# Reordering VectorE and ScalarE work in the conditioning and the first ternary MLP of a four-layer kernel

## The chip, the cores and the metric

The kernel runs on the 8 cores of one Trainium2 chip. Cores 0 to 3 work on the first of two sequences, cores 4 to 7 on the second; each core computes the first three layers for the whole of its sequence and the last layer for its own quarter of the rows. The cores exchange no data. The metric is the device time of the slowest core in microseconds (us), lower being better.

Engines are named as in the profile: PE (TensorE matmuls), PEld (TensorE weight loads), DVE (VectorE), ACT (ScalarE), POOL (GpSimd), SP (SyncE, which here only issues DMAs). Each engine runs its own queue of instructions in order and waits on semaphores that others raise.

## What is computed

Four layers follow one another, of which the change touches the first. Of that layer this matters:

```python
def _act_quant(x):                      # per row
    scale = 127.0 / jnp.clip(jnp.max(jnp.abs(x), axis=-1, keepdims=True), 1e-05)
    return jnp.clip(jnp.round(x * scale), -128, 127) / scale

def _weight_quant(w):                   # ternary, one scale per matrix
    scale = 1.0 / jnp.clip(jnp.mean(jnp.abs(w)), 1e-05)
    return jnp.clip(jnp.round(w * scale), -1, 1) / scale

def _bitlinear(x, w, nw, b=None):       # y = quantized(rms-normed x * nw) @ ternary(w).T + b
    ...

def _hgrn_mlp(x, wg, ng, wd, nd):
    y = _bitlinear(x, wg, ng)
    gate, y = jnp.split(y, 2, axis=-1)
    return _bitlinear(jax.nn.silu(gate) * y, wd, nd)

cc = jax.nn.silu(c)                     # conditioning: one row of 256
h = _bitlinear(cc, wa0, na0)
h = _hgrn_mlp(h, wa1, na1, wa2, na2)
h = _bitlinear(h, wa3, na3, ba3)
h = _rmsnorm(h, wr, 1e-06)
params = _bitlinear(h, wa4, na4, ba4)   # wa4 is 1536 x 1536
s_msa, sc_msa, g_msa, s_mlp, sc_mlp, g_mlp = jnp.split(params, 6, axis=1)
mx = _layernorm(x) * (1 + sc_msa[:, None, :]) + s_msa[:, None, :]
...                                     # the HGRN mixer: gates, scan, output
mlp_in = _layernorm(x) * (1 + sc_mlp[:, None, :]) + s_mlp[:, None, :]
x = x + g_mlp[:, None, :] * _hgrn_mlp(mlp_in, wm1, nm1, wm2, nm2)
```

## The kernel before

The program is a chain of blocks; each ends in a barrier of all engines. In order: conditioning (`condition`), HGRN gates, HGRN scan, the first ternary MLP (`ternary_mlp`, layer 0), then layers 1 to 3 with their attentions and MLPs; layer 2 calls `ternary_mlp` once more, without gating. Within a block the order of every engine's work is written out by hand; there is no scheduler.

**Conditioning.** The row c goes through five ternary products. The last matrix, wa4, comes as six pieces of 128 x 3072. Its mean magnitude is added up in shares: ACT takes most of it (`big_sum`, L384), DVE a sixth of the last piece (L727). PE adds the shares over the partitions (L457), DVE forms the scale (L730 to L732). Then DVE scales and shifts five pieces (`big_shift`, L571) and ACT turns each into its sign (`big_signs`, L393); the sixth piece is taken by DVE as two comparisons (`side`, L575). PE multiplies each piece as soon as it is ready (L502), and DVE writes the parameters (L653). In ACT's queue two sums over the HGRN output and MLP weights (L441) stand ahead of the signs. DVE also computes the layer norm's statistics of the eight row tiles of x: `x_sums` (L667, one per tile) and `x_statistics` (L672, L674); POOL takes a power of the result (L363). The sums of tiles 0 and 1 stand in wa3's chain, those of 2 and 3 behind `wa4_moments`, those of 4 to 7 and the statistics behind `wa4_ints`, ahead of L727. `gate_sums` (L679) are three sums over the gates' weights.

**First ternary MLP.** The 1024 rows of a core are 8 tiles of 128 in two chunks of four. A chunk is normed, filmed, weighted (POOL, L1774) and quantized (DVE, `row_quantize`: maximum L1663, then L1666 to L1675) before PE turns it and ACT reads it back as integers (L1903). Chunk 0 was quantized in the block before. For each tile PE makes two halves of the product with the up weights (L1869); ACT applies SiLU to the one (`activate`, L1932) and DVE multiplies it with the other (`hidden_row`, L1689, the tile product). POOL weights that (L1819), ACT adds up its squares (`sum_squares`, L1947), POOL takes the root (L1824, L1825). Two tiles later DVE finds the maximum (L1699) and the scale (L1706 to L1716), ACT rounds (L1958), PE turns (L1843), ACT reads, and PE multiplies with the down weights (L1879); DVE (L1727) and POOL (L1794) add the result to x.

Chunk 1's quantization needs ACT's sums of its squares (`row_sums`, L1916) and a power of POOL on those (L1779). Two other jobs are placed in the first iterations: ACT converts layer 1's qkv weights to bf16 (`high_weights`, L1963), and DVE subtracts that from the original, which leaves the low part (L1750, 128 x 1536, for which it waits on the conversion). PE's product for a tile waits for the tile product before it, since both use the same PSUM banks, and the first half waits for the activation before it.

## Time and profile before

| | us |
|---|---|
| median of 3 runs | 912.53 (912.44 to 913.51) |
| profiled execution, device time | 914.83 |
| its span, slowest core (core 7) | 913.3 |
| spans of the eight cores | 900.4 to 913.3 |
| busy in the span: PE / DVE / ACT / POOL | 687.1 / 660.8 / 538.5 / 257.0 |

On core 7 the conditioning lies between 0 and about 81 us, the first ternary MLP between 192 and 255. A row of a timeline gives start, duration, engine, line of the kernel, operation, the tiles written and read with their shapes, and how many instructions are merged; the bracket at its end is the time for which the engine stood idle before it, and what ended that. Shares of the whole span are averages over stages with different limits; the rows of one stage, engine beside engine, show what waits there.

### The profile page before, as it was taken

The numbers are of one execution on the slowest core, as the hardware profiler recorded it, in microseconds if no ns is written. First come the engines' busy times: TensorE is split into PE (matmuls) and PEld (weight loads), VectorE is DVE, ScalarE is ACT, GpSimd is POOL, SyncE is SP. The second block draws the span as 40 slices with busy tenths as digits, with TensorE's granted clock in tenths as the row PEclk, the third lists the DMA queues.
The fourth block names the chain that finished last, engine by engine and source line by source line (L and its number), as shares of the span: only waits on it lengthen the run. The fifth ranks groups of instructions, "written<-read, shape, count | busy, mean of one in ns | idle before, by whom it ended". The sixth has DMA issues, their size and how long they took to land. (4 is left out here: it accounts for less than half of the span.)

```text
span 913.3 us, 16961 instructions; the slowest of 8 cores (900.4 to 913.3 us)
## 1 busy us (share of the span) xinstructions
PE 687.1 (75%) x5329; PEld 352.6 (39%) x5329; DVE 660.8 (72%) x1374; ACT 538.5 (59%) x685; POOL 257.0 (28%) x246
## 2 busy tenths in 40 slices
PE   1226773345779999999975878899999998386776
PEld 0113432213545433333342566543333335154464
DVE  3568948777776999999327467699999944787532
ACT  4877871146744598777853623457777785254422
POOL 1113226446634004000003923400720000544433
PEclk9657696567979999999997997999999999677897
DMA  8995000040033101000003003210100000301000
GB/s 247 335 308 173 38 1 1 1 147 4 1 121 95 36 2 37 2 2 2 2 2 149 1 14 135 79 36 1 37 2 2 2 2 2 149 1 41 1 1 13
DMA packets 18614, 50.80 MB, mean 56 GB/s; under 512 B 3920, under 2 KB 10973, under 8 KB 15966
## 3 DMA queue, kind: packets, MB, share of 16 engines
q1 hardware_dynamic: 18520, 49.70, 16.5%
q8 instruction: 47, 0.77, 0.3%
q14 instruction: 39, 0.32, 0.1%
q10 hardware_dynamic: 8, 0.00, 0.0%
HBM read 45.16 MB, written 4.47 MB: 54 GB/s over the span
## 5 line engine op out<-in xcount | busy, mean ns | idle before, releaser
L2914 ACT ACTIVATE arena<-ps 128x1024 f32<-128x1024 f32 x256 | 247.9, 1022 | 74.0 <-PE ps L2768 73.2
L2862 DVE TENSOR_REDUCE arena<-ps 128x1 f32<-128x512 f32 x448 | 275.8, 682 | 9.5 <-PE ps L2738 7.3
L2784 PE MATMUL ps<-arena 128*32 128x256 f32 x2048 | 158.6, 390 | 3.3 <-issue 1.2
L2738 PE MATMUL ps<-arena 48*128 48x512 bf16 x480 | 150.4, 380 | 1.1 <-DVE arena L2859 0.8
L2768 PE MATMUL ps<-arena 49*128 49x512 bf16 x512 | 114.7, 381 | 4.8 <-ACT arena L2914 4.7
L2738 PEld LDWEIGHTS ps<-arena 48*128 48x128 bf16 x480 | 40.7, 93 | 122.6 <-issue 118.2
L2067 POOL TENSOR_TENSOR arena<-arena,neghalf 128x4 f32<-128x4 f32 (+1 forms) x12 | 16.9, 1405 | 238.5 <-DVE arena L2033 130.5
L163 ACT ACT_TABLE_LOAD x15 | 19.2, 1283 | 98.6 <-PEq L3000 22.4
L2201 PE MATMUL ps<-arena,w 128*128 128x512 bf16 (+1 forms) x244 | 62.2, 420 | 13.7 <-DVE arena L2193 13.5
L2784 PEld LDWEIGHTS ps<-arena 128*32 128x32 f32 x2048 | 43.4, 108 | 69.2 <-issue 63.8
L1455 PE MATMUL ps<-ident,arena 128*128 128x128 f32 x108 | 20.7, 352 | 49.1 <-DVE arena L1350 18.3
L2700 POOL COPY arena<-arena 128x64 f32<-128x64 f32 x64 | 11.6, 236 | 159.7 <-PE ps L2784 159.4
L1843 PE MATMUL ps<-ident,arena 128*128 128x128 f32 x160 | 27.3, 327 | 34.2 <-PEq L3000 9.6
L2201 PE MATMUL ps<-w,arena 128*128 128x256 bf16 x380 | 45.0, 279 | 3.8 <-DVE arena L2340 1.5
L2201 PEld LDWEIGHTS ps<-arena,w 128*128 128x128 bf16 x244 | 27.1, 113 | 45.3 <-issue 29.5
L158 PE MATMUL ps<-ident 128*128 128x128 f32 x345 | 42.3, 281 | 1.8 <-PEq L2654 1.2
L1869 PE MATMUL ps<-w,arena 128*128 128x512 bf16 x96 | 32.0, 484 | 13.8 <-DVE arena L1689 9.5
L2201 PEld LDWEIGHTS ps<-w,arena 128*128 128x128 bf16 x380 | 37.7, 100 | 10.4 <-issue 4.9
L158 PEld LDWEIGHTS ps<-ident 128*128 128x128 f32 x345 | 40.0, 146 | 4.0 <-issue 3.7
L2768 PEld LDWEIGHTS ps<-arena 49*128 49x128 bf16 x512 | 30.1, 93 | 28.1 <-issue 22.5
L2880 DVE RECIPROCAL arena<-ps 128x16 f32<-128x16 f32 x16 | 4.0, 249 | 49.6 <-PE ps L2793 49.6
L1843 PEld LDWEIGHTS ps<-ident,arena 128*128 128x128 f32 x160 | 22.8, 171 | 42.0 <-issue 41.6
(392 smaller groups left out, 1217.0 us busy)
## 6 DMA issues: line engine op xcount, KB each, us to landing
arena<-in_ada_w SPq DMA_DIRECT2D x6, 1536.0 KB, 22.8
arena<-in_w SPq DMA_DIRECT2D x9, 1024.0 KB, 10.8
arena<-qk SPq DMA_DIRECT2D x72, 64.0 KB, 2.3
qk<-arena SPq DMA_DIRECT2D x16, 256.0 KB, 2.2
arena<-in_cond_w SPq DMA_DIRECT2D x1, 3584.0 KB, 14.0
arena<-in_w SPq DMA_DIRECT2D x3, 768.0 KB, 7.1
arena<-in_ada_w SPq DMA_DIRECT2D x1, 1792.0 KB, 10.4
arena<-in_w SPq DMA_DIRECT2D x7, 256.0 KB, 18.8
```

Source lines behind the costliest of these rows:

```text
L158: nc.tensor.transpose(m.ps[:, bank * BANK:bank * BANK + P], m.ident[:, :], m.ident[:, :])
L163: m.act_chain.link(act, nc.scalar.activation(m.first_act[:, :], m.ones[:, 0:1], function))
L1455: mm = nc.tensor.transpose(m.ps[:, bank + t * P:bank + (t + 1) * P], src[:, t, k * P:(k + 1) * P], m.ident[:, :])
L1843: mm = nc.tensor.transpose(m.ps[:, bank + t * P:bank + (t + 1) * P], src[:, t, :], m.ident[:, :])
L1869: mm = nc.tensor.matmul(m.ps[:, base + j * BANK:base + (j + 1) * BANK], ints[:, c % 2, k, t * P:(t + 1) * P], w_up[:, k, cols], start=(k = ...
L2067: pool.tensor_tensor(rstd[:, c % 2, 0:n], ve[:, c % 2, 0:n], m.neghalf[:, 0:n], ALU.pow).then_inc(rstd_ready.sem, 1)
L2201: mm = nc.tensor.matmul(out, lhs, rhs, start=(j == 0), stop=(j == n - 1))
L2738: return nc.tensor.matmul(m.ps[:, bank:bank + BANK], q_st[rows, s, j // 2, q * P:(q + 1) * P], k_st[rows, s, j // 2, half * BANK:(half + 1 ...
L2768: mm = nc.tensor.matmul(m.ps[:, bank:bank + BANK], k_st[rows, s, r, t * P:(t + 1) * P], q_st[rows, s, r, q * HALF:(q + 1) * HALF], start=T ...
L2784: mm = nc.tensor.matmul(m.ps[32 * j:32 * j + 32, PV_BANK + cols.start:PV_BANK + cols.stop], v_st[:, h // 2 % 2, t, j, :], prob[:, step % S ...
L2862: nc.vector.tensor_reduce(maxes[:, h % 2, col, half:half + 1], m.ps[:, bank:bank + BANK], AX.X, ALU.max).then_inc(maxed.sem, 1)
L2914: nc.scalar.activation(prob[:, step % SLOTS, 2 * r:2 * r + 2, :].rearrange("p j n -> p (j n)"), m.ps[:, (2 + 2 * r) * BANK:(4 + 2 * r) * B ...
```

## The change

It moves instructions within the queues of DVE and ACT and splits one; what is computed stays the same.

- Conditioning: the sums of tiles 4 to 7 go ahead of wa3's output, the statistics behind the second shift, the fifth shift ahead of the gate sums.
- First ternary MLP: `row_quantize` loses its maximum to a new function `largest_rows`, which stays in iteration 0; the rest of chunk 1's quantization goes to iteration 1, behind the second tile's product. ACT's squares of chunk 1 (`row_sums(1)`) go ahead of its second activation, its conversion of the qkv weights goes to the end of iteration 1. The low part of the qkv weights is made in three thirds, in iterations 3, 4 and 5.

```diff
             run("wa3", lambda: x_sums(range(2)))
             begin(dve, "wa3", "dequant")
             nc.vector.tensor_scalar(st[0:B, 7:8], st[0:B, 4:5], wmean[0:B, 3:4], 1.0 / 127, ALU.mult, ALU.mult).then_inc(row_step.sem, 1)
+            x_sums(range(4, T))
             wa3_out()
             weighted_columns()
             wa4_moments()
             x_sums(range(2, 4))
             wa4_ints()
-            x_sums(range(4, T))
-            x_statistics()
             dve.wait_ge(*wa4_in[pieces].upto(16))
...
             big_shift(0)
             big_shift(1)
+            x_statistics()
             side(above, 0.5, ALU.is_gt)
             big_shift(2)
             big_shift(3)
+            big_shift(4)
             gate_sums()
-            big_shift(4)
             side(below, -0.5, ALU.is_lt)
...
-            def row_quantize(c):
+            def largest_rows(c):
                 p = c % 2
                 dve.wait_ge(*weighted.upto(c))
                 link(nc.vector.tensor_reduce(am[:, p, :], rows_w[:, p, :, :], AX.X, ALU.max, apply_absolute_value=True))
+
+            def row_quantize(c):
+                p = c % 2
                 if gated:
                     dve.wait_ge(*rstd2_ready.upto(c))
...
                 if i == 0:
+                    largest_rows(1)
+                if i == (1 if gated else 0):
                     row_quantize(1)
-                if gated and i == 0:
+                if gated and 3 <= i < 6:
                     dve.wait_ge(*w_high.upto(1))
-                    mark(nc.vector.tensor_tensor(qkv_low, qkv_raw, qkv_high, ALU.subtract))
+                    part = slice((i - 3) * qkv_n // 3, (i - 2) * qkv_n // 3)
+                    mark(nc.vector.tensor_tensor(qkv_low[:, part], qkv_raw[:, part], qkv_high[:, part], ALU.subtract))
...
             if gated:
                 activate(0)
+                row_sums(1)
...
                 if ahead < T:
                     activate(ahead)
-                if gated and i == 0:
-                    row_sums(1)
...
-                if gated and i == 0:
+                if gated and i == 1:
                     high_weights()
```

In the changed kernel the lines below the first edit are numbered a few higher: L726 is the former L727, L1669 to L1678 the former L1666 to L1675, L1692 the former L1689, L1702 the former L1699, L1756 the former L1750, L1938 the former L1932, L1922 the former L1916, L1953 the former L1947, L1969 the former L1963.

DVE's queue in the conditioning, between the end of `wa4_ints` and the shifts, as one piece of the difference (L667 are the sums, L672 and L674 the statistics, L571 the shifts):

```order
-L667 BN_STATS arena<-X 128x6 x4
+L726 TENSOR_REDUCE arena<-arena 128x1
+L729 TENSOR_REDUCE arena<-ps 128x1
+L730 TENSOR_SCALAR arena<-arena 128x1
+L731 RECIPROCAL arena<-arena 128x1
+L571 TENSOR_SCALAR arena<-arena 128x3072 x2
 L672 BN_AGGR rows<-arena 128x2 x8
 L674 TENSOR_SCALAR arena<-rows 128x8
-L727 TENSOR_REDUCE arena<-arena 128x1
-L730 TENSOR_REDUCE arena<-ps 128x1
-L731 TENSOR_SCALAR arena<-arena 128x1
-L732 RECIPROCAL arena<-arena 128x1
```

Sums and statistics no longer stand ahead of DVE's share of the weight sum; the statistics come after two shifts.

DVE's queue at the head of the MLP's tile loop, before (`ps` is PSUM, `w` the bf16 weights):

```order
L1689 SCALAR_TENSOR_TENSOR arena<-ps,arena 128x1024
L1663 TENSOR_REDUCE arena<-arena 128x4
L1666 TENSOR_TENSOR arena<-arena 128x4
L1667 TENSOR_SCALAR arena<-arena 128x4
L1670 TENSOR_SCALAR arena<-arena,wmean 128x4
L1671 RECIPROCAL arena<-arena 128x4
L1673 TENSOR_TENSOR arena<-arena 128x4
L1675 TENSOR_SCALAR arena<-arena 128x256 x4
L1750 TENSOR_TENSOR w<-arena,w 128x1536
L1689 SCALAR_TENSOR_TENSOR arena<-ps,arena 128x1024
L1699 TENSOR_REDUCE arena<-arena 128x1
```

Quantization and low part both stand ahead of the second tile product here. The same place of DVE's queue in the changed kernel:

```order
L1663 TENSOR_REDUCE arena<-arena 128x4
L1692 SCALAR_TENSOR_TENSOR arena<-ps,arena 128x1024
L1669 TENSOR_TENSOR arena<-arena 128x4
L1670 TENSOR_SCALAR arena<-arena 128x4
L1673 TENSOR_SCALAR arena<-arena,wmean 128x4
L1674 RECIPROCAL arena<-arena 128x4
L1676 TENSOR_TENSOR arena<-arena 128x4
L1678 TENSOR_SCALAR arena<-arena 128x256 x4
L1702 TENSOR_REDUCE arena<-arena 128x1
L1692 SCALAR_TENSOR_TENSOR arena<-ps,arena 128x1024
```

The second tile product has moved from behind the quantization and the low part to ahead of both; the low part is gone from here.

DVE's queue in iteration 3, after (the same three rows stand in iterations 4 and 5):

```order
L1719 TENSOR_SCALAR arena<-arena 128x1
L1756 TENSOR_TENSOR w<-arena,w 128x512
L1702 TENSOR_REDUCE arena<-arena 128x1
L1692 SCALAR_TENSOR_TENSOR arena<-ps,arena 128x1024
L1709 TENSOR_SCALAR arena<-arena 128x1
```

A third of the low part stands between the scale of one tile and the maximum of the next.

ACT's queue at the head of the tile loop, before:

```order
L1903 ACTIVATE arena<-ps 128x512 x2
L1932 ACTIVATE arena<-ps,arena 128x1024 x2
L1916 ACTIVATE arena<-arena 128x256 x4
L1947 ACTIVATE arena<-arena 128x1024
L1963 ACTIVATE w<-arena 128x1536
L1932 ACTIVATE arena<-ps,arena 128x1024
L1947 ACTIVATE arena<-arena 128x1024
```

Squares and conversion lie between the second activation and the third here. The same place of ACT's queue in the changed kernel:

```order
L1909 ACTIVATE arena<-ps 128x512 x2
L1938 ACTIVATE arena<-ps,arena 128x1024
L1922 ACTIVATE arena<-arena 128x256 x4
L1938 ACTIVATE arena<-ps,arena 128x1024
L1953 ACTIVATE arena<-arena 128x1024
L1938 ACTIVATE arena<-ps,arena 128x1024
L1953 ACTIVATE arena<-arena 128x1024
L1969 ACTIVATE w<-arena 128x1536
```

The squares of chunk 1 (four of 128 x 256) have moved ahead of the second activation, the conversion (128 x 1536) behind the third activation and the second tile's squares.

## Rows read from the trace of the kernel before

**Rows 1.** The page's first line: span, instructions, and the spans of all cores

```profile
span 913.3 us, 16961 instructions; the slowest of 8 cores (900.4 to 913.3 us)
```

**Rows 2.** Spans of the cores: core, us from first to last instruction, mean granted TensorE clock

```profile
core 0: 913.1 us, clock 0.894
```

**Rows 3.** Timeline of DVE, core 7, conditioning: start, us, engine, line, operation, [idle before <-releaser]

```profile
49.69 0.16 DVE L610 COPY arena<-ps 128x1 f32<-128x1 f32 x1 [2.40 <-PE ps L491]
...
56.14 1.40 DVE L667 BATCH_NORM_STATS2 arena<-X 128x6 f32<-128x256 f32 x4
...
58.50 0.69 DVE L727 TENSOR_REDUCE arena<-arena 128x1 f32<-128x512 f32 x1
```

**Rows 4.** Timeline of ACT, core 7, conditioning

```profile
56.21 0.63 ACT L384 ACTIVATE w<-arena 128x512 bf16<-128x512 f32 x1
...
59.52 1.91 ACT L441 ACTIVATE w<-arena 128x2048 bf16<-128x2048 f32 x1 [1.97 <-DMA arena<-in_w]
...
62.88 2.86 ACT L393 ACTIVATE w<-arena,unshift 128x3072 bf16<-128x3072 f32 x1 [1.36 <-DVE arena L571]
```

**Rows 5.** Windows, core 7: us, PE, PEld, DVE, ACT, POOL busy, PEclk, DMA, GB/s

```profile
208.00:212.00 4.00, 0.00 (x0) 0.00 (x0) 3.86 (x7) 0.00 (x0) 0.20 (x1) 0.50 0.01 2
```

**Rows 6.** Timeline of PE, core 7, first ternary MLP

```profile
212.45 3.57 PE L1869 MATMUL ps<-w,arena 128*128 128x512 bf16 x8 [9.48 <-DVE arena L1689]
```

**Rows 7.** Timeline of DVE, core 7, first ternary MLP

```profile
205.01 2.23 DVE L1666 TENSOR_TENSOR arena<-arena 128x4 f32<-128x4 f32 x1 [3.22 <-POOL arena L1779]
...
208.31 1.14 DVE L1675 TENSOR_SCALAR arena<-arena 128x256 f32<-128x256 f32 x4
...
209.37 1.75 DVE L1750 TENSOR_TENSOR w<-arena,w 128x1536 bf16<-128x1536 f32 x1
...
212.23 1.21 DVE L1699 TENSOR_REDUCE arena<-arena 128x1 f32<-128x1024 f32 x1
...
214.63 1.28 DVE L1689 SCALAR_TENSOR_TENSOR arena<-ps,arena 128x1024 f32<-128x1024 f32 x1 [1.20 <-PE ps L1869]
...
218.97 1.28 DVE L1689 SCALAR_TENSOR_TENSOR arena<-ps,arena 128x1024 f32<-128x1024 f32 x1 [1.09 <-PE ps L1869]
...
220.88 0.20 DVE L1716 TENSOR_SCALAR arena<-arena 128x1 f32<-128x1 f32 x1
...
232.13 1.28 DVE L1689 SCALAR_TENSOR_TENSOR arena<-ps,arena 128x1024 f32<-128x1024 f32 x1 [0.50 <-ACT arena L1947]
```

**Rows 8.** Timeline of ACT, core 7, first ternary MLP

```profile
200.69 1.11 ACT L1932 ACTIVATE arena<-ps,arena 128x1024 f32<-128x1024 f32 x1 [2.30 <-PE ps L1869]
...
201.70 0.41 ACT L1916 ACTIVATE arena<-arena 128x256 bf16<-128x256 f32 x1
...
217.19 1.24 ACT L1903 ACTIVATE arena<-ps 128x512 bf16<-128x512 f32 x2
...
220.40 1.11 ACT L1932 ACTIVATE arena<-ps,arena 128x1024 f32<-128x1024 f32 x1
...
224.53 1.11 ACT L1932 ACTIVATE arena<-ps,arena 128x1024 f32<-128x1024 f32 x1
```

**Rows 9.** Timeline of POOL, core 7, first ternary MLP

```profile
198.12 2.35 POOL L1774 TENSOR_TENSOR arena<-arena,srow 128x1024 f32<-128x1024 f32 x1 [2.32 <-DVE arena L1651]
...
204.88 2.34 POOL L1819 TENSOR_TENSOR arena<-arena,srow 128x1024 f32<-128x1024 f32 x1
...
207.64 0.56 POOL L1825 TENSOR_TENSOR arena<-arena,neghalf 128x1 f32<-128x1 f32 x1
```

**Rows 10.** Windows in the gates block, core 0 first, core 3 second, columns as above

```profile
104.00:108.00 4.00, 4.00 (x27) 2.25 (x26) 3.68 (x8) 3.96 (x8) 1.67 (x2) 1.00 0.00 0
...
104.00:108.00 4.00, 3.88 (x19) 2.72 (x20) 3.68 (x8) 2.71 (x3) 1.71 (x2) 0.50 0.00 0
```

**Rows 11.** ACT's first instruction of the scan block, core 0 first, core 3 second

```profile
132.97 1.28 ACT L163 ACT_TABLE_LOAD   x1 [0.27 <-PEq L1074]
...
139.01 1.28 ACT L163 ACT_TABLE_LOAD   x1 [0.27 <-PEq L1074]
```

## The prediction, made before the changed kernel ran

> **What bounds the kernel now.** I read the page's first line, then the spans of the cores, then the two blocks that the change touches, engine by engine in order of time. The eight cores exchange nothing; the slowest sets the time, at 913.3 us [rows 1], and core 0 ends beside it [rows 2]. The profiled execution took 914.83 us, 1.5 more than its span and 2.3 more than the median of 912.53. Every block ends in a barrier of all engines, so what a block saves is kept unless a later block is paced differently. A change is worth what its block's last chain loses.
>
> In the conditioning block DVE adds up its share of the last weight matrix only after the row statistics of x: four sums begin at 56.14, the share (L727) at 58.50 [rows 3], though ACT's last share starts at 56.21 and is over by 57.0 [rows 4]. The weight scale, the first shift and ACT's first sign at 62.88 (released by DVE) all hang on L727. From there ACT signs five pieces back to back, and the last product follows the last sign: a late first sign is a late end. Earlier, DVE stands idle for 2.40 before L610 [rows 3].
>
> In the first ternary MLP there is a hole. PE waits 9.48 us until 212.45 for DVE's second tile product, L1689 [rows 6]. That product stands in DVE's queue behind chunk 1's quantization, which waits 3.22 us for POOL and then, with the low weights L1750 at its end, holds DVE from 205.01 to 209.37 + 1.75 = 211.1 [rows 7]. PE comes back at the lower clock: 0.50, that is 1.2 GHz, from 208 to 212 [rows 5]. From 217.19 on ACT works without a pause, 4.13 us a tile (220.40 to 224.53) [rows 8]; this queue, started late, sets the block's end.
>
> **Conditioning.** The four sums put behind L718 cost 1.40 and lie wholly in the idle 2.40 before L610; with no such gap they would cost 1.40 on the chain. With sums and statistics gone from in front of it, L727 moves up by 58.50 - 56.14 = 2.36. ACT's last share then ends level with it (56.21 + 0.63 and some 0.2 for its accumulator), so the weight scale comes about 2.2 earlier. What is late next is ACT itself: the first sign stands behind L441, which a DMA starts at 59.52 and which lasts 1.91, with its accumulator to about 61.6 [rows 4]. So the first sign moves from 62.88 to 61.6: **1.3 us**, not 2.2. The statistics now stand behind two shifts. The four sums left them 2.36 - 1.40 = 1.0 on DVE; the third sign needs the third shift only 5.5 us after the first sign, and the fifth shift goes ahead of the gate sums, so the signs stay back to back. On a core whose load for L441 lands earlier that 1.0 becomes visible, and the gain ends at some 1.5. Ends: 0 (the statistics cost what the share gave) and 2.2; I take 1.3, the rows of the slowest core.
>
> **MLP, the second tile's product goes first.** Its conditions are TensorE's product and ACT's second activation, which starts at 200.69 and lasts 1.11 [rows 8]. So the product can run at 201.95 instead of 211.1. Squares ahead of that activation: the film is there at 198.12, when POOL starts on it [rows 9]; four squares of 0.41 (L1916), with accumulators 1.7, end at about 199.9, before 200.69 [rows 8]. They cost nothing while the film comes before 198.9; after that each 0.1 us late is 0.1 on the activation. From the squares' end, 201.70 + 1.7, to L1666 at 205.01 POOL's two small operations took 1.6; now they follow POOL's weighted multiply, which ends at 198.12 + 2.35 = 200.5, and are done at about 202.
>
> **Chunk 1's quantization.** It begins behind the product, at about 203.3, with L1666. In the trace this 4-element operation took 2.23 us, from 205.01 to 207.24, and ended when POOL's L1819, 204.88 + 2.34, ended [rows 7, 9]. In the changed order POOL starts that same L1819 for tile 0 at 202, so L1666 gets through at about 204.3. From its end to the four L1675 lay 1.1 us (207.24 to 208.31): they want to start at 205.4. By then tile 1 is waiting for POOL, which is through with its two small operations 1.0 after L1819 (207.22 to 207.64 + 0.56), so its next L1819 starts at 205.3 and holds the four until 207.6. With 1.14 they end at 208.7, only 0.8 sooner than the 208.31 + 1.14 before. (If DVE wins that race of 0.1 us, 206.5.) But L1750 no longer follows: the maximum (L1699, 1.21) ends at 209.8 and the third product starts there rather than at 214.63, its matmuls long done. Chunk 1's turned rows reach ACT at about 209.3 rather than 217.19: ACT's unbroken stretch begins **7.9 us** earlier. The conversion L1963 moves one tile on, into ACT's remaining idle time.
>
> **The low weights in thirds.** Each is 1.75 / 3 = 0.58 on DVE, behind the quantization of tiles 1, 2 and 3. The trace has L1750 only while POOL is idle. The nearest rows disagree: L1750 itself gives 0.58 and no wait; L1666, with two SBUF sources like L1750, waited for POOL's whole multiply. After a product POOL starts its 2.35 at once (0.15 later), and DVE reaches the third 0.8 after the product (218.97 + 1.28 to 220.88 + 0.20), so each would wait 1.7. I take the waiting, since L1666 met the very same POOL instruction. Queued behind a third are the next maximum and the next product; PE, ACT and POOL all wait for that product. A tile then takes 1.28 + 0.15 + 2.35 + 0.58 + 1.21 - 0.1 = 5.5 on DVE, against 4.39 before (218.97 to 232.13, three tiles) and ACT's 4.13. ACT loses up to 5.5 - 4.13 = 1.4 in each, 4.1 in three; the first may be hidden, as ACT still works off rows and conversion, which leaves 2.7. I take 3.0. The MLP block gains 7.9 - 3.0 = **4.9 us**. With no wait anywhere it gains 7.9; if each wait lands on ACT in full, 3 x 1.8, it gains 2.5.
>
> The Trainium skill, "SBUF — State Buffer", section "Who interferes with whom", says that a VectorE instruction with two SBUF inputs contends with a GpSimd instruction that reads SBUF, and that whichever issues first keeps the shared ports for its whole length. That speaks against the thirds at this place. The 2.23 us of L1666 agree with it; by the rule the block gains 4.9, without it 7.9.
>
> **Sum.** 1.3 + 4.9 = 6.2 us off the slowest core. From the median: 912.53 - 6.2 = **906.3 us**. Later blocks start from a barrier and shift whole. The layer-2 call of the same function keeps its order.
>
> **The rivals.** (1) *POOL's multiply does not hold the thirds.* For it: L1750 shows no wait of its own. Against it: L1666. Then 7.9 + 1.3 = 9.2: 903.3 us, and up to 2 less if the four L1675 slip in before POOL as well.
>
> (2) *The change does not free the chain.* The quantization itself is done only 0.8 us sooner. If the thirds' waits land on ACT in full (5.4) and L1963, now between two tiles, adds its 1.47 there, 7.9 - 6.9 = 1.0 is left in the MLP; with 1.0 of statistics showing in the conditioning 0.3 there. Together 1.3 us: 911.2, within 0.2% (1.8 us, about what a measurement of this kernel can tell from no change).
>
> (3) *Slower: TensorE's clock in the hgrn gates block.* Core 0 had 1.00 (2.4 GHz) there from 104 to 108, core 3 0.50 (1.2 GHz) [rows 10], and core 3 begins the next block at 139.01, core 0 at 132.97 [rows 11]: 6.0 us apart with the same code. The change moves this block by 1.3 us against whatever sets that clock. If core 0, already at 913.1, gets core 3's clock there, its span is 919.1 less the gain: slower by over 0.2% as soon as the gain is under 4.0, some 915. Against it: the gain has to come out low as well, and a slow core may as easily draw a better clock.
>
> **How the numbers follow.** Forecast, waits as worked out, gain 4 to 8: 0.60. Rival 1, gain 8 to 11: 0.18. Rival 2, or a gain that the clock eats to within 0.2%: 0.10. A gain of 2 to 4, cut by either: 0.07. Rival 3: 0.05. So faster by over 0.2%: 0.60 + 0.18 + 0.07 = 0.85; within: 0.10; slower: 0.05. The likeliest gives 906.3. The range goes down to rival 1 with most of its extra 2 (901.5) and up to the thirds in full with nothing from the conditioning (912.53 - 2.5 = 910.0).
>
> **What would show it.** In the conditioning: DVE's share near 56.3, ACT's first sign near 61.6 behind ACT's own queue, four sums in the gap before L610. In the MLP, all 1.3 us earlier: the second product near 201.95, PE's wait of 9.48 gone and no 0.50 after it, chunk 1 quantized near 208.7. Three thirds of some 2.3 us each where they wait, 0.6 where they don't, and products 5.5 apart around them. The forecast is wrong if the thirds show 0.6 (rival 1), if ACT pauses for another engine behind its rows (rival 2), or if a block that the change does not touch differs by several us at another granted clock (rival 3).

## The result, and the profile after

The changed kernel takes 0.9942 of the time before, 95% interval 0.9924 to 0.996: 908.2 us median (907.19 to 909.97) against 912.53. The forecast was 906.3, range 901.5 to 910.0. In the profiled execution (909.97 us) the page's first line now reads, where [rows 1] had 913.3:

```profile
span 907.7 us, 16965 instructions; the slowest of 8 cores (898.1 to 907.7 us)
```

**Which block lost how much.** ACT opens each block with a table load (L163). These are ACT's timelines of core 7 before and core 2 after: the load that opens the gates block, the one that opens the first ternary MLP, the one that follows it.

```profile
80.94 1.28 ACT L163 ACT_TABLE_LOAD   x1 [2.06 <-PEq L293]
...
192.36 1.28 ACT L163 ACT_TABLE_LOAD   x1 [5.75 <-PEq L1285]
...
254.65 1.28 ACT L163 ACT_TABLE_LOAD   x1 [6.18 <-PEq L1610]
```

```profile
80.06 1.28 ACT L163 ACT_TABLE_LOAD   x1 [2.52 <-PEq L293]
...
191.49 1.28 ACT L163 ACT_TABLE_LOAD   x1 [5.76 <-PEq L1285]
...
250.09 1.28 ACT L163 ACT_TABLE_LOAD   x1 [6.14 <-PEq L1610]
```

The MLP lasts 254.65 - 192.36 = 62.3 before and 250.09 - 191.49 = 58.6 after, **3.7 us less**. Over all cores it is 62.2 to 62.4 on six before (59.8 on two), 58.5 to 58.6 on seven after (57.4 on one); between the shorter ones it is some 2.4 less. The conditioning is read from DVE's scale of wa3 (L718, at 47.08 on core 7 before), since loads shift its absolute times from run to run: 80.94 - 47.08 = 33.86 before, 80.06 - 47.35 = 32.71 after, **1.1 us less** (33.85 to 34.2 before; 32.7 on seven cores after, 33.3 on one). Together 4.8; medians give 4.3, the ratio 5.3. The blocks that the change leaves alone differ among cores by TensorE's clock: the gates block 51.8 to 58.1 before and 52.0 to 54.5 after, a dense MLP further on 56.1 to 60.6 in both.

One later block gives back 0.35. It has no edited line, and it takes 19.65 on all eight cores before and 20.0 on all eight after. The difference lies in one place of DVE's queue; this is core 2 after, and before no idle time stands there (L2978):

```profile
771.06 1.14 DVE L2983 TENSOR_SCALAR arena<-arena,rows 128x256 f32<-128x256 f32 x4 [0.46 <-DVE rows L2981]
```

Of the kernels below, those with the low weights in three pieces have the 20.0 and those with them whole the 19.65; the one with three maxima added has 19.65 too. What makes this wait is not shown. "Later blocks start from a barrier and shift whole" was wrong by that much.

**Conditioning after**, DVE, then ACT, of core 2 (against [rows 3, 4]):

```profile
47.35 0.20 DVE L718 TENSOR_SCALAR arena<-arena 1x1 f32<-1x1 f32 x1
47.48 1.38 DVE L667 BATCH_NORM_STATS2 arena<-X 128x6 f32<-128x256 f32 x4
49.95 0.16 DVE L610 COPY arena<-ps 128x1 f32<-128x1 f32 x1 [1.09 <-PE ps L491]
...
56.44 0.69 DVE L726 TENSOR_REDUCE arena<-arena 128x1 f32<-128x512 f32 x1
```

```profile
59.06 1.91 ACT L441 ACTIVATE w<-arena 128x2048 bf16<-128x2048 f32 x1 [1.24 <-DMA arena<-in_w]
...
61.26 2.86 ACT L393 ACTIVATE w<-arena,unshift 128x3072 bf16<-128x3072 f32 x1 [0.20 <-ACT w L441]
```

The four sums sit in the old gap (idle before L610: 1.09, was 2.40). DVE's share starts at 56.44 instead of 58.50, level with ACT's last one (56.48). The first sign follows ACT's own queue (0.20), where DVE released it before.

**The MLP after**, DVE, POOL, ACT and PE of core 2 (against [rows 6 to 9]), and PE's window around the remaining gap (against [rows 5]):

```profile
201.18 1.28 DVE L1692 SCALAR_TENSOR_TENSOR arena<-ps,arena 128x1024 f32<-128x1024 f32 x1 [0.24 <-ACT arena L1938]
...
204.47 3.14 DVE L1678 TENSOR_SCALAR arena<-arena 128x256 f32<-128x256 f32 x4
...
212.26 1.28 DVE L1692 SCALAR_TENSOR_TENSOR arena<-ps,arena 128x1024 f32<-128x1024 f32 x1 [0.37 <-PE ps L1875]
...
214.29 2.30 DVE L1756 TENSOR_TENSOR w<-arena,w 128x512 bf16<-128x512 f32 x1
...
217.65 1.27 DVE L1692 SCALAR_TENSOR_TENSOR arena<-ps,arena 128x1024 f32<-128x1024 f32 x1
...
219.66 2.37 DVE L1756 TENSOR_TENSOR w<-arena,w 128x512 bf16<-128x512 f32 x1
...
223.08 1.27 DVE L1692 SCALAR_TENSOR_TENSOR arena<-ps,arena 128x1024 f32<-128x1024 f32 x1
...
225.10 2.36 DVE L1756 TENSOR_TENSOR w<-arena,w 128x512 bf16<-128x512 f32 x1
...
228.90 1.27 DVE L1692 SCALAR_TENSOR_TENSOR arena<-ps,arena 128x1024 f32<-128x1024 f32 x1
```

```profile
204.33 2.35 POOL L1825 TENSOR_TENSOR arena<-arena,srow 128x1024 f32<-128x1024 f32 x1
...
213.69 2.35 POOL L1825 TENSOR_TENSOR arena<-arena,srow 128x1024 f32<-128x1024 f32 x1 [0.28 <-DVE arena L1692]
```

```profile
209.06 0.60 ACT L1909 ACTIVATE arena<-ps 128x512 bf16<-128x512 f32 x1 [2.26 <-PE ps L1849]
...
213.73 1.11 ACT L1938 ACTIVATE arena<-ps,arena 128x1024 f32<-128x1024 f32 x1 [1.16 <-PE ps L1875]
...
230.38 1.06 ACT L1953 ACTIVATE arena<-arena 128x1024 bf16<-128x1024 f32 x1 [1.49 <-DVE arena L1692]
```

```profile
207.87 1.94 PE L1849 MATMUL ps<-ident,arena 128*128 128x128 f32 x8 [3.31 <-DVE arena L1678]
210.09 3.50 PE L1875 MATMUL ps<-w,arena 128*128 128x512 bf16 x8 [0.27 <-DVE arena L1692]
```

```profile
207.00:211.00 4.00, 2.86 (x11) 1.97 (x12) 3.79 (x10) 1.69 (x3) 1.59 (x2) 0.50 0.00 0
```

Each third (L1756) starts 0.5 or 0.6 behind a multiply of POOL (L1825; the first of the three is shown), takes 2.30 to 2.37, and the products L1692 stand 5.4 to 5.8 apart around them. The 9.48 gap of PE is cut into smaller ones, but one of 3.31 is left, behind L1678, and PE has the lower clock after it: 0.50, and 3.50 us for a product group. L1678 itself (L1675 before) takes 3.14 instead of 1.14: POOL's multiply for tile 1 began 0.14 ahead of it.

### The profile page after: what moved, and what is told of

Read it like the earlier page. It is cut to its first block and busy times, and to the rows that moved or that the text cites. A ratio compares the mean times of both kernels' runs of the same rounds, so it can differ in the third digit from the quotient of the medians.

```text
span 907.7 us, 16965 instructions; the slowest of 8 cores (898.1 to 907.7 us)
## 1 busy us (share of the span) xinstructions
PE 685.2 (75%) x5329; PEld 349.6 (39%) x5329; DVE 665.9 (73%) x1376; ACT 539.0 (59%) x685; POOL 258.1 (28%) x246
## 3 DMA queue, kind: packets, MB, share of 16 engines
q1 hardware_dynamic: 18520, 49.70, 17.5%
## 5 line engine op out<-in xcount | busy, mean ns | idle before, releaser
L1455 PE MATMUL ps<-ident,arena 128*128 128x128 f32 x108 | 20.2, 346 | 49.2 <-DVE arena L1350 18.3
L1849 PE MATMUL ps<-ident,arena 128*128 128x128 f32 x160 | 25.7, 313 | 38.6 <-PEq L3005 10.0
L1849 PEld LDWEIGHTS ps<-ident,arena 128*128 128x128 f32 x160 | 21.0, 162 | 46.6 <-issue 46.2
L1455 PEld LDWEIGHTS ps<-ident,arena 128*128 128x128 f32 x108 | 16.5, 181 | 52.5 <-issue 52.0
```

Of the source, the lines that this page charges most:

```text
L1455: mm = nc.tensor.transpose(m.ps[:, bank + t * P:bank + (t + 1) * P], src[:, t, k * P:(k + 1) * P], m.ident[:, :])
L1849: mm = nc.tensor.transpose(m.ps[:, bank + t * P:bank + (t + 1) * P], src[:, t, :], m.ident[:, :])
```

## The experiments

All leave the computation as it is, except that one adds three maxima that nothing uses. Times of a block are per core, from the profiled execution of each kernel. In the table "quantized" is the end of chunk 1's quantization, "rows" its arrival at ACT, then the fourth and the eighth tile product on DVE, all in us from the block's first instruction, of the core named; last, the block on that core and the ratio to the time before (95% interval). What lies behind the eighth product takes 16.4 to 19.0, in part by TensorE's clock, so the block's lengths have steps that no edit made.

| kernel (core) | quantized | rows | 4th | 8th | MLP | ratio |
|---|---|---|---|---|---|---|
| before (7) | 17.1 | 24.8 | 26.6 | 44.0 | 62.3 | 1 |
| changed (2) | 16.1 | 17.6 | 20.8 | 41.0 | 58.6 | 0.9942 [0.9924, 0.996] |
| conditioning alone (0) | 17.1 | 24.8 | 26.6 | 44.0 | 62.3 | 0.9994 [0.9968, 1.0021] |
| MLP half alone (1) | 16.1 | 17.1 | 20.8 | 40.9 | 58.6 | 0.995 [0.9925, 0.9974] |
| squares alone (1) | 14.1 | 21.9 | 23.5 | 40.9 | 59.2 | 0.9969 [0.9943, 0.9995] |
| thirds alone (3) | 17.1 | 23.2 | 24.1 | 43.8 | 61.4 | 0.9977 [0.9958, 0.9995] |
| changed, squares undone (0) | 18.9 | 20.3 | 23.5 | 43.7 | 61.3 | 0.9962 [0.9946, 0.9978] |
| changed, product order undone (7) | 14.1 | 20.0 | 20.9 | 40.5 | 58.2 | 0.993 [0.9906, 0.9954] |
| the same, thirds late (4) | 14.1 | 20.0 | 20.8 | 38.9 | 56.5 | 0.9916 [0.989, 0.9943] |
| changed, low weights whole (3) | 16.1 | 17.1 | 22.4 | 39.9 | 58.1 | 0.9936 [0.9915, 0.9957] |
| changed, thirds late (3) | 16.1 | 17.6 | 20.8 | 38.2 | 55.7 | 0.9925 [0.9897, 0.9953] |
| changed, POOL waits (2) | 14.1 | 15.2 | 18.3 | 34.6 | 51.2 | 0.986 [0.9817, 0.9902] |
| both of these (2) | 14.1 | 15.2 | 18.3 | 34.6 | 52.2 | 0.9887 [0.9865, 0.991] |

### Do the halves add up?

The theory is that the two halves are separate and each is read in its own block. The first kernel is the one before with the conditioning edits alone, the second the changed one with the same lines put back:

```diff
+            x_sums(range(4, T))
             wa3_out()
...
-            x_sums(range(4, T))
-            x_statistics()
             dve.wait_ge(*wa4_in[pieces].upto(16))
...
             big_shift(1)
+            x_statistics()
...
+            big_shift(4)
             gate_sums()
-            big_shift(4)
```

> Only the conditioning half of the change, on the kernel before. Measured on each core: from the start of DVE's operation behind the scale of wa3 (L718) to the table load that opens the hgrn gates block, 33.86 us before, 32.7 after the whole change; and the length of the first ternary MLP, 62.3 before. Theory (the two halves add up): the first becomes 32.7 (1.1 less), the MLP stays 62.3, the time falls by about 1.1 us, to some 911.4 against 912.5. Rival (the conditioning only looks shorter since DMAs of the run fell otherwise): the first stretch stays at 33.9 and the time is unchanged. Rival (the shift of the gates block by 1 us moves TensorE's clock there): the gates block, 52 to 58 us before, comes out outside those lengths on most cores.

> Only the MLP half: the changed kernel with the conditioning put back as it was. Theory (halves add up): from L718 to the gates block 33.9 us again; the first ternary MLP 58.6 us where it was 62.3, so about 3.7 less, and the time some 908.8 to 909.3. Rival (the MLP's gain depends on when the block starts, as its loads then arrive earlier or later): the MLP comes out away from 58.6 by over 0.5 us.

Both held, but for two cores of the second kernel at 57.7, a step as on the core with 57.4 above. From L718 to the gates block the first took 32.7 us on six cores, the second 34.0 to 34.2. The first kernel's MLP is that of before (62.1 to 62.3 on four cores, 59.8 to 59.9 on four), the second's that of the changed one (58.6 on the other six). The whole time of the first can't be told from no change (0.9994); only the block shows its 1.1 us. One of its cores gained nothing, 34.05, and ACT's timeline of that core 3 says why:

```profile
60.81 1.91 ACT L441 ACTIVATE w<-arena 128x2048 bf16<-128x2048 f32 x1 [3.18 <-DMA arena<-in_w]
...
63.02 2.86 ACT L393 ACTIVATE w<-arena,unshift 128x3072 bf16<-128x3072 f32 x1 [0.20 <-ACT w L441]
```

Here the load for L441 came late (3.18 idle behind a DMA), and the first sign waited for ACT's own queue, as on the others, only later. What is next late is ACT behind that DMA.

### Which edit of the MLP half does the work?

The prediction built the gain on the second product going ahead of the quantization. The rival is that the squares do it, by freeing POOL and with it the quantization. First one edit alone, on the kernel before:

```diff
                 activate(0)
+                row_sums(1)
             else:
...
-                if gated and i == 0:
-                    row_sums(1)
```

> The kernel before with one edit: ACT squares chunk 1's rows ahead of its second activation. POOL's two small operations then end about 3 us sooner, at about 202 instead of 204.9. Theory: chunk 1's quantization, which in the kernel before waited 3.22 us for POOL, starts that much sooner with the second product still behind it: the hole of 9.48 us on PE shrinks by up to 2.7 us and the MLP comes to 59.6 to 60.5. Rival (POOL, free earlier, starts tile 1's multiply earlier and holds the 128x4 operations as before): the quantization ends within 1 us of where it did, and the MLP keeps 61.5 to 62.3.

```diff
-                if gated and i == 0:
+                if gated and 3 <= i < 6:
                     dve.wait_ge(*w_high.upto(1))
-                    mark(nc.vector.tensor_tensor(qkv_low, qkv_raw, qkv_high, ALU.subtract))
+                    part = slice((i - 3) * qkv_n // 3, (i - 2) * qkv_n // 3)
+                    mark(nc.vector.tensor_tensor(qkv_low[:, part], qkv_raw[:, part], qkv_high[:, part], ALU.subtract))
```

> The kernel before with one edit: the low weights are no longer subtracted whole in DVE's first iteration but in thirds behind the quantization of tiles 1 to 3; the order of product and quantization stays. Theory (each third waits for the weighted multiply that POOL starts beside it): each third takes 2.3 us, products 5.4 apart around them; DVE's second product comes at the same place, its maximum and third product 1.75 earlier, and three thirds cost ACT up to 1.3 each, so the MLP is 62.3 - 1.75 + 2.7 = about 63.2, longer than before. Rival (the thirds cost their own 0.58 and nothing waits): 62.3 - 1.75 = 60.5, or a little more if 0.58 each shows.

The squares alone gave 3.1 of the 3.7 us (62.3 to 59.2, and as much at the eighth product; some 2.4 between the cores that kept TensorE's full clock at the block's end, 59.8 to 57.5), with the second product still behind the quantization. DVE's timeline of core 1:

```profile
201.92 2.23 DVE L1666 TENSOR_TENSOR arena<-arena 128x4 f32<-128x4 f32 x1 [0.22 <-POOL arena L1779]
...
205.22 1.14 DVE L1675 TENSOR_SCALAR arena<-arena 128x256 f32<-128x256 f32 x4
```

L1666 still meets POOL's multiply (2.23), but starts 9.7 us into the block instead of 12.65 [rows 7], and the four L1675 run free in 1.14. The thirds alone gave 1.0 (61.3 to 61.4 on four cores, 60.2 to 60.5 on four), between theory and rival: the first third took 0.68, the other two 2.50 and 2.36. So two of three were held, not all; the first began 0.2 ahead of POOL's multiply. Only 0.2 of the 1.0 are there at the eighth product (44.0, 43.8); the rest comes behind it.

Then one edit undone in the changed kernel. The squares put back:

```diff
                 activate(0)
-                row_sums(1)
...
+                if gated and i == 0:
+                    row_sums(1)
```

> The changed kernel with one edit undone: ACT squares chunk 1's rows behind its second activation again, product and thirds as changed. Theory (the squares are what bring the quantization forward, the product only fills the hole): chunk 1 is quantized about 3 us later than in the changed kernel, at 19 us from the block's start instead of 16.1 (and 14.1 with the squares alone), and the MLP is 61 to 62.3. Rival (the product ahead of the quantization carries the gain): 58.6 to 59.

The quantization put back ahead of the product, with the thirds at their place, and then with the thirds moved to `8 <= i < 11`:

```diff
-                if i == (1 if gated else 0):
+                if i == 0:
                     row_quantize(1)
```

> The changed kernel with one edit undone: chunk 1's quantization stands ahead of the second tile's product again, squares and thirds as changed. Theory (with the product ahead, POOL starts tile 1's multiply sooner and holds the quantization 2 us, which gives back most of what the product gains): quantized 14.1 us from the block's start, L1678 in 1.14, and the MLP 57.5 to 59.5, within 1 us of 58.6. Rival (the second product ahead is worth the hole it fills): 61 or more, that is 59.2 with the squares alone, 1.7 less for the low weights gone from that place, 3.6 more for the thirds.

> As the one before, with the thirds behind tiles 8 to 10. It takes the thirds out of the comparison: what is left against the kernel with late thirds alone (55.7 to 56.5) is the place of the second product. Theory (product ahead gives back through POOL what it gains): 55 to 57. Rival (product ahead is worth some 2 us or more by itself): 57.5 or more. With POOL's wait in place of this, the block took 52.2.

All three came out as the theory had it: without the squares 60.9 to 61.6 on seven cores (62.6 on one), with the order undone 58.1 to 58.4 on all eight, with late thirds 56.4 to 56.6 on seven (57.5 on one, which took 18.3 behind the eighth product where the others took 17.5). **Beside the squares and the thirds, the second product's place cost 0.4 us**: 58.2 without it, 58.6 with it, and the same 0.4 at the eighth product (40.5, 41.0); the whole times (0.993, 0.9942) don't part them. It did bring chunk 1's rows to ACT 2.4 sooner (20.0, 17.6), but at the fourth product nothing is left of that (20.9, 20.8). Why can be read from POOL's and DVE's timelines of the kernel with the order undone (core 7):

```profile
205.11 2.35 POOL L1825 TENSOR_TENSOR arena<-arena,srow 128x1024 f32<-128x1024 f32 x1 [2.59 <-DVE arena L1692]
...
212.75 2.70 POOL L1825 TENSOR_TENSOR arena<-arena,srow 128x1024 f32<-128x1024 f32 x1
```

```profile
202.63 1.14 DVE L1678 TENSOR_SCALAR arena<-arena 128x256 f32<-128x256 f32 x4
...
212.54 0.68 DVE L1756 TENSOR_TENSOR w<-arena,w 128x512 bf16<-128x512 f32 x1
```

POOL's multiply for tile 1 can only start behind the second product (2.59 idle, released by L1692), so it meets no L1678 (1.14); and the first third (0.68) begins 0.2 ahead of a multiply, which then takes 2.70 itself. Put the product ahead, and POOL starts early and holds both: 2.0 + 1.6 us. With the thirds out of the way the same edit does gain, 56.5 to 55.7. One by one the edits give -3.1, -1.0 and +0.4, together the -3.7 measured: squares and thirds on the kernel before, the product in the changed one. The later place of the conversion was not undone by itself; the sum leaves about nothing for it.

### What holds a third?

The theory is that POOL's multiply holds a two-source operation that starts behind it; the rival, that the third costs its own 0.58 anywhere. The thirds moved:

```diff
-                if gated and 3 <= i < 6:
+                if gated and 8 <= i < 11:
                     dve.wait_ge(*w_high.upto(1))
-                    part = slice((i - 3) * qkv_n // 3, (i - 2) * qkv_n // 3)
+                    part = slice((i - 8) * qkv_n // 3, (i - 7) * qkv_n // 3)
```

> The changed kernel with one edit: the three thirds of the low weights follow the quantization of tiles 8 to 10 instead of 1 to 3, where POOL has done all its weighted multiplies. Theory (POOL's multiply holds a two-source DVE operation): each third takes 0.6 us instead of 2.37, products around tiles 3 to 6 are 4.4 apart instead of 5.4, and the first ternary MLP is about 2.3 us shorter: 56.3 against 58.6; the time some 2 us under the changed kernel. Rival (POOL doesn't matter, the thirds cost their own 0.58 wherever they stand and ACT's pauses come from something else): the MLP stays at 58.6, within 0.5.

And the same with something else in their old place:

```diff
+                if gated and 3 <= i < 6:
...
+                    mark(nc.vector.tensor_reduce(probe[:, i - 3:i - 2], qkv_raw[:, part], AX.X, ALU.max))
```

> As the kernel with the thirds behind tiles 8 to 10, plus at the thirds' old places behind tiles 1 to 3 an extra maximum over the same 512 columns, whose result nothing uses: one SBUF source instead of two, at the same time as POOL's multiply. Theory (two SBUF sources are what collides): the extra maxima take 0.6 to 0.7 us each, with no wait, products about 4.9 apart. Rival (any DVE operation on the raw weights at that moment is held by POOL's multiply): each takes 2.3, products 5.4 apart, and the MLP is as long as with the thirds there, 58.6.

Late thirds take 0.68 each and the block is 2.9 us shorter (55.6 to 55.7 on six cores, 56.4 and 56.6 on two), 2.8 of it by the eighth product: the rival falls. The products, expected 4.4 apart, stand 3.4 to 5.6 apart. The second kernel, executed once, POOL and DVE of core 5:

```profile
213.70 2.36 POOL L1830 TENSOR_TENSOR arena<-arena,srow 128x1024 f32<-128x1024 f32 x1 [0.29 <-DVE arena L1693]
```

```profile
214.30 0.68 DVE L1757 TENSOR_REDUCE arena<-arena 128x1 f32<-128x512 f32 x1
```

The maximum runs in the middle of the very multiply that held the third, over the same 512 columns, in 0.68, as do the other two (218.04 beside POOL's 217.95, 223.36 beside 222.82), and the block is as long as without them (55.7 to 55.8 on four cores, 56.4 to 56.6 on four). So it is the subtraction that is held and not whatever DVE does there. That its two SBUF sources are the reason is not shown by this run alone, since the maximum differs in kind and output too; and L1678, which is held as well, has one tensor as its source and not two. The Trainium skill, "SBUF — State Buffer", section "Who interferes with whom", says that a VectorE instruction with two SBUF inputs contends with a GpSimd instruction that reads SBUF, that `tensor_reduce` never contends on trn2, and that `tensor_scalar` can, in a mode that takes two ports. L1678 is a `tensor_scalar`; the rows agree with all three, though whether L1678 ran in such a mode no row says.

> The changed kernel with one edit: the low weights are subtracted whole again, right behind chunk 1's quantization, when POOL has just ended its multiply for tile 1. Theory (what costs is the meeting with POOL's multiply, not the length): one operation of 1.75 us, no wait; the third product goes 1.75 later but the products behind it are no longer 5.4 apart, so the MLP is 56.3 to 57.4, against 58.6 with the thirds behind tiles 1 to 3 and 55.7 with them behind tiles 8 to 10. Rival (splitting it is what keeps it off the chain): 58.6 + 1.75 - 3 x 0.58 or more, at least 58.6.

```diff
-                if gated and 3 <= i < 6:
+                if gated and i == 1:
                     dve.wait_ge(*w_high.upto(1))
-                    part = slice((i - 3) * qkv_n // 3, (i - 2) * qkv_n // 3)
-                    mark(nc.vector.tensor_tensor(qkv_low[:, part], qkv_raw[:, part], qkv_high[:, part], ALU.subtract))
+                    mark(nc.vector.tensor_tensor(qkv_low, qkv_raw, qkv_high, ALU.subtract))
```

The operation took 1.75 with no wait, as expected, and the eighth product came 1.1 us sooner than in the changed kernel; 1.7 later than with late thirds, since the 1.75 lie on the chain; but the block came to 58.1 to 58.3, which neither side had named. PE of core 3 shows where it went:

```profile
237.22 1.79 PE L1848 MATMUL ps<-ident,arena 128*128 128x128 f32 x8 [2.19 <-ACT arena L1963]
```

After an idle 2.19 PE had the lower clock near the block's end (1.79, and 1.91 for the group behind it; at the full clock they take 1.06 and 1.04). All eight cores of this kernel took 18.3 from the eighth product to the block's end. Four cores of the kernel before did too, core 7 among them; core 4 kept the full clock after the same 2.19 and took 16.6. With that, the block would have been some 56.5 here, an estimate from 39.9 + 16.6: inside the theory's range, so by this estimate the miss lies in the clock.

### Taking POOL out of the quantization's way

```diff
                     pool.wait_ge(*hid_ready.upto(i + 1))
+                    if i == 1:
+                        pool.wait_ge(*quant_ready.upto(1))
```

> The changed kernel with one edit: POOL waits for the end of chunk 1's quantization before it starts tile 1's weighted multiply. Theory (in the changed kernel the four 128x512 operations of chunk 1, L1678, take 3.14 instead of 1.14 because POOL's multiply for tile 1 started 0.14 ahead of them): L1678 takes 1.14, chunk 1's rows reach ACT about 2.0 us sooner, POOL's multiply for tile 1 starts some 1.3 later, and the MLP is about 1.8 us shorter than 58.6. Rival (the third product, which needs POOL's tile 1 only by its maximum, is set by TensorE and by POOL's multiply): what the quantization gains is lost behind POOL, and the MLP stays within 0.5 of 58.6.

> The changed kernel with both edits: thirds behind tiles 8 to 10, and POOL's multiply for tile 1 behind chunk 1's quantization. Theory: the two waits for POOL are separate and their prices add: about 2.3 + 1.3 us, the MLP near 55 and the time some 3.5 us under the changed kernel. Rival (once one is gone, ACT's own 4.13 us a tile sets the block): no more than the better of the two alone, 56.3.

The second kernel joins this wait to the late thirds. (L1678 is four operations of 128x256, not 128x512.) Both sides were far off: the first kernel's block is **51.2 us** on seven cores, 7.4 less than the changed kernel's, the second's 52.2 on four cores, 52.9 on three and 54.1 on one. The expected 2.0 us are there (L1678 in 1.14). The rest can be read from DVE, POOL and PE of core 2:

```profile
202.73 1.14 DVE L1678 TENSOR_SCALAR arena<-arena 128x256 f32<-128x256 f32 x4
...
210.08 0.68 DVE L1756 TENSOR_TENSOR w<-arena,w 128x512 bf16<-128x512 f32 x1
```

```profile
204.01 2.36 POOL L1827 TENSOR_TENSOR arena<-arena,srow 128x1024 f32<-128x1024 f32 x1 [1.40 <-DVE arena L1678]
...
207.32 2.37 POOL L1827 TENSOR_TENSOR arena<-arena,srow 128x1024 f32<-128x1024 f32 x1
...
211.14 2.36 POOL L1827 TENSOR_TENSOR arena<-arena,srow 128x1024 f32<-128x1024 f32 x1
```

```profile
204.12 1.07 PE L1851 MATMUL ps<-ident,arena 128*128 128x128 f32 x8 [1.32 <-DVE arena L1678]
...
229.51 1.07 PE L1851 MATMUL ps<-ident,arena 128*128 128x128 f32 x8 [2.19 <-ACT arena L1966]
```

The gap of PE shrinks to 1.32, and its clock stays full (1.07 for the eight, where 1.94 stood). And the thirds, at the same place in the program, are free, 0.68 for each of the three: for the first, POOL, one multiply behind, ends at 207.32 + 2.37 = 209.69, the third starts at 210.08, and POOL's next multiply comes at 211.14, after it. A third is held or not by the phase between DVE and POOL. Up to the eighth product this gives 6.3 of the 7.4. The last 1.0 comes behind it and is the clock again: after the idle 2.19 PE's group took 1.07 here and 1.65 on core 2 of the changed kernel. Core 4 of the same run is the counter-example (53.3 us): DVE, POOL and PE there.

```profile
215.96 1.28 DVE L1692 SCALAR_TENSOR_TENSOR arena<-ps,arena 128x1024 f32<-128x1024 f32 x1 [1.42 <-ACT arena L1955]
...
217.99 2.36 DVE L1756 TENSOR_TENSOR w<-arena,w 128x512 bf16<-128x512 f32 x1
```

```profile
217.45 2.35 POOL L1827 TENSOR_TENSOR arena<-arena,srow 128x1024 f32<-128x1024 f32 x1 [0.65 <-DVE arena L1692]
```

```profile
205.08 3.21 PE L1877 MATMUL ps<-w,arena 128*128 128x512 bf16 x8 [1.15 <-DVE arena L1692]
```

PE fell to the lower clock (3.21 for a group that takes 1.89), though its gap behind L1678 was 1.36, hardly more than on core 2; so a short gap does not by itself keep the clock. ACT came late, the product waited 1.42 for it, POOL had time to catch up, began its multiply with that product, and the third behind it took 2.36 again. With the thirds late the tile products are the same to 0.1 us at the eighth, but two of the thirds then lie in the block's tail, where nothing hides them: 0.9 us more, at the full clock in both. So POOL's wait with the thirds where the change put them beats the kernel before and the changed one: 901.57 us median, 0.986 of the time before.

## Why the prediction was right, and where it was wrong

**Conditioning, 1.3 us forecast, 1.1 measured.** The step "what is late next is ACT itself" is shown by ACT's rows above and by core 3 of the conditioning kernel. On core 2 the first sign came 1.9 us sooner counted from L718 (61.26 - 47.35 = 13.91, against 62.88 - 47.08 = 15.80), yet the block ended only 1.15 sooner. The load for L441 came earlier on this core than on core 7, so that the 1.1 is near the 1.3 partly by luck. What is late next after ACT is DVE. Its timeline on core 7 before, then on core 2 after, and PE's there:

```profile
60.91 3.55 DVE L571 TENSOR_SCALAR arena<-arena 128x3072 f32<-128x3072 f32 x2
...
73.43 1.81 DVE L575 TENSOR_SCALAR w<-arena 128x3072 bf16<-128x3072 f32 x1
```

```profile
59.03 3.55 DVE L571 TENSOR_SCALAR arena<-arena 128x3072 f32<-128x3072 f32 x2
62.50 0.64 DVE L672 BATCH_NORM_AGGREGATE rows<-arena 128x2 f32<-128x6 f32 x8
...
63.35 1.82 DVE L575 TENSOR_SCALAR w<-arena 128x3072 bf16<-128x3072 f32 x1
...
72.75 1.80 DVE L575 TENSOR_SCALAR w<-arena 128x3072 bf16<-128x3072 f32 x1
```

```profile
74.70 1.46 PE L502 MATMUL ps<-w,arena 128*128 128x512 bf16 x6 [0.39 <-DVE w L575]
```

PE's product of the second comparison (L575) waits 0.39 for it. DVE's first shift came 2.15 sooner, counted from L718 (11.68, was 13.83), but from there to the second comparison's start it took 13.72 instead of 12.52. Of these 1.2 the statistics are 0.85 (62.50 to 63.35), and the five shifts, 9.52 in all where they took 9.24, are 0.3. So the text's sentence that the statistics show on a core whose load lands early is borne out.

**MLP, 4.9 us forecast, 3.7 measured; the place of the waits right.** The quantization 0.8 sooner: 1.0 measured. Rows at ACT 7.9 sooner: 7.3 on core 2, 7.7 on four others. Thirds held by POOL 2.3 each, products 5.5 apart: 2.30 to 2.37, and 5.4 to 5.8. Their loss of 3.0: with the thirds late the eighth product comes 2.8 sooner.

**The step that failed: "PE's wait of 9.48 gone and no 0.50 after it".** A gap of 3.31 stayed, and the lower clock after it: L1875 took 3.50 instead of 1.89. Behind its rows ACT waited 0.26 and 1.16 for PE, where it had worked without a pause before, and its next activation (213.73; 220.40 in [rows 8]) came only 5.8 sooner. At the eighth product, behind the thirds, 3.0 were left: 7.26 - 1.42 - 2.80 = 3.04. The stretch from there to the block's end is 17.65 where it was 18.3, which the text had not foreseen either and which makes the 3.7. A gap followed from the text's own times: PE's turn of chunk 1 had to wait for the quantization at 208.7, and its work behind a product at 201.95 is short.

**The step that was put down to the wrong edit.** The text counted of the squares only that they "cost nothing" (true: ACT's second activation still waits 0.71 for PE behind them) and followed the gain along the product that goes first. The runs turn that round: the squares gained 3.1, the product lost 0.4. The working held the pieces (POOL's small operations done at 202, its next multiply holding the four L1675 until 207.6), but did not put them together: the product ahead is what lets POOL start that multiply before the quantization.

**Rival 1** (POOL does not hold the thirds) falls with the three rows of L1756 at 2.3 in the changed kernel. **Rival 2** (1.3 us in all) fell in its size: the waits cost 2.8, not 5.4. **Rival 3** did not occur: the gates block stayed within 52.0 to 54.5. That such a draw is possible was seen before the change; that it comes from the shift is not shown by any run.

## What to carry to other kernels

Before putting a producer ahead of a piece of work, ask what its consumer on another engine will start with it, and whether that can be in the way of the work just passed; here one line, a wait on POOL, was worth twice the MLP half of the change. A two-source subtraction on DVE beside POOL's long multiply had no fixed price here, 0.68 or 2.3: read whether POOL starts with it or is one step behind; on seven cores of that kernel the phase repeated from tile to tile. And undo each edit alone: a total that comes out near the forecast doesn't say that the edit you credited has earned it.

## What was not expected of the hardware

The wait for POOL lasts to the end of POOL's multiply or does not occur: 2.36 or 0.68 for the same instruction at the same place, on two cores of one run. TensorE's clock differs between cores in the same stretch of the same program: with the squares alone three cores had the lower clock near the MLP's end and took 59.2 to 59.3, five kept the full one and took 57.4 to 57.5, so a block's length has steps of 1.7 us that no edit made. And the hold goes both ways: the multiply of POOL that began 0.2 behind a third took 2.70 (212.75, order undone) where the others took 2.35.
